# Fused adaLN block: TensorE fed with zeros in the first two gaps, loads and small modulation work reordered

## The diff under test

- GpSimd first clears the first 128x512 block of `sq_hi` (2 KB a partition), which nothing uses before slot 0. TensorE multiplies it by itself into half of `fc_ps`, 14 times before modulation group 0 and 11 times between the first transposes of x and the values of tile 0. Nothing reads these sums.
- The load of the value, query and gate weights moves from ScalarE's queue to SyncE's, behind modulation group 0, and the tokens of tile 1 move ahead of the vectors and of modulation group 1.
- On TensorE modulation group 1 moves behind the values of tile 0.
- On VectorE the low part of h of tile 1 moves behind the y statistics of tile 0. `one_plus(SCALE_B)` moves behind z and the first step of the norm of x of tile 2, `hold_from_zero(GAIN_B)` and the division by the steps behind the low part of z.
- On ScalarE `modulate_x` of tile 2 moves ahead of the gate of tile 1.

```diff
--- before.py
+++ after.py
@@ -153,6 +153,8 @@
         pair = [psum("pair0"), psum("pair1")]
         fc_ps = psum("fc_ps")
         drive = psum("drive")
+
+        idle_hi = sq_hi[:, 0, :]
         block = ctx.enter_context(nc.Block())
@@ -184,6 +186,7 @@
             sem, ("fc_summed", "relu_ready", "sq_ready", "sq_hi_ready", "sq_lo_ready"))
         last_lo_ready = sem("last_lo_ready")
         half_done = sem("half_done")
+        idle_zero = sem("idle_zero")
         half_normed = sem("half_normed")
         proj_done, spike_step, drive_read, result_ready = map(
             sem, ("proj_done", "spike_step", "drive_read", "result_ready"))
@@ -289,9 +292,10 @@
             load_tokens(0, 0)
             load_modulation(0)
+            sp.dma_start(raw_qvg.rearrange("p (k n) -> p k n", k=H), w_qvg_t).then_inc(qvg_in, 16)
+            load_tokens(1, 1)
             sp.dma_start(per_channel[:, :, :], vectors).then_inc(vectors_in, 16)
             load_modulation(1)
-            load_tokens(1, 1)
             sp.dma_start(raw_wo.rearrange("p (k n) -> p k n", k=H), w_o_t).then_inc(wo_in, 16)
             sp.dma_start(raw_fc.rearrange("p (k n) -> p k n", k=H), w_fc_t).then_inc(fc_in, 16)
             sp.wait_ge(by_token_normed, 1)
@@ -352,6 +356,7 @@
         @block.gpsimd
         def _(pool):
+            nc.gpsimd.memset(idle_hi.bitcast(F32), 0.0).then_inc(idle_zero, 1)
             nc.gpsimd.memset(ident[:, :], 0.0).then_inc(ident_zero, 1)
             nc.gpsimd.memset(minus_half[:, :], -0.5).then_inc(consts_ready, 1)
             nc.gpsimd.memset(eps[:, :], EPS).then_inc(consts_ready, 1)
@@ -423,7 +428,6 @@
         @block.scalar
         def _(act):
             act.dma_start(c_sb[:, :, :], c_t).then_inc(c_in, 16)
-            act.dma_start(raw_qvg.rearrange("p (k n) -> p k n", k=H), w_qvg_t).then_inc(qvg_in, 16)
             def weight_high(arrived, raw, hi):
                 act.wait_ge(arrived, 16)
@@ -569,8 +573,8 @@
             affine_y(-2)
             z_high(-1)
+            modulate_x(-1, 1)
             gating(-1)
-            modulate_x(-1, 1)
             h_high(-1)
             act.wait_ge(mod_ready, 3)
             modulate_m(-1, 1)
@@ -881,21 +885,21 @@
             q_times_state(-2, 0)
             stats_settled("x", -2)
             moments_of("x")
-            h_low(-2)
             stats_of("y", -2, 0)
             stats_settled("y", -2)
             moments_of("y")
+            h_low(-2)
             modulation_sums(2)
             normalise_by_token("y", -2, 0)
             scan(-1, 1)
+            gated(-1)
+            centre("x", -1, 1, 1, halves=H)
             then(one_plus(SCALE_B))
+            scale("x", -1, 1, halves=H)
+            z_low(-1)
             then(hold_from_zero(GAIN_B))
             gain_b_per_step().then_inc(mod_ready, 1)
-            gated(-1)
-            centre("x", -1, 1, 1, halves=H)
-            z_low(-1)
-            scale("x", -1, 1, halves=H)
             dve.wait_ge(z_lo_ready, 1)
             q_times_state(-1, 1)
             dve.wait_ge(mod_ready, 2)
@@ -1085,14 +1089,21 @@
                         project(s, k)
+            def keep_busy(count):
+                for _ in range(count):
+                    nc.tensor.matmul(half(fc_ps, 1), idle_hi[:, 0:P], idle_hi, start=True, stop=True)
+
+            pe.wait_ge(idle_zero, 1)
+            keep_busy(14)
             pe.wait_ge(c_act_ready, 1)
             modulation(0)
             pe.wait_ge(consts_ready, 3)
             turn_back("x", 0)
-            modulation(1)
+            keep_busy(11)
             pe.wait_ge(w_lo_ready, 1)
             values(-2, 0)
+            modulation(1)
             turn_back("x", 1)
             queries(-2, 0)
             pe.wait_ge(mod_ready, 2)
```

## The program it belongs to

```python
mod = (silu(c) @ wmod).reshape(8, 6, 1, -1)
sa, ca, ga, sb, cb, gb = (mod[:, i] for i in range(6))
ga, gb = (sign_or_plus(g) * maximum(abs(g), 0.25) for g in (ga, gb))

h = layernorm(x) * (1 + ca) + sa
q, v = h @ Wq.T, h @ Wv.T
state = decay_scan(v, decay)                  # along the tokens of a sequence
y = layernorm(q * state) * ln_gamma + ln_beta
z = y * silu(h @ Wg.T)
x = x + ga * (z @ Wo.T)

m = layernorm(x) * (1 + cb) + sb
drive = square(relu(m @ W_fc.T)) @ W_proj.T   # 256 -> 1024 -> 256
x = x + gb * spikes_in_5_steps(drive) / 5     # count of spikes, by thresholds
```

## Where the time went without the edit

| | before |
|---|---|
| median of 3 runs | 612.72 us (611.8 to 612.97) |
| profiled execution | 612.71 us, span 610.9 us |
| granted TensorE clock, mean | 0.996 of full speed |
| TensorE busy | 590.7 us, 97% of the span |
| VectorE busy | 504.8 us, 83% |
| ScalarE busy | 370.5 us, 61% |
| GpSimd busy | 263.9 us, 43% |
| chain that ended last | TensorE 84%, VectorE 6%, DMA 3% |

### Profiler output for the unedited kernel

One profiled execution on the slowest core, in us unless ns is written; L12 is line 12 of the kernel. 1 busy time (PEld: TensorE's weight loads), 2 busy tenths in 40 slices (PEclk: granted clock), 3 DMA queues, 4 the chain that ended last, 5 costly groups with the idle time before them and its releaser, 6 DMA issues.

```text
span 610.9 us, 8167 instructions
## 1 busy us (share of the span) xinstructions
PE 590.7 (97%) x2664; PEld 479.8 (79%) x2664; DVE 504.8 (83%) x872; ACT 370.5 (61%) x546; POOL 263.9 (43%) x235
## 2 busy tenths in 40 slices
PE   4979999999999999999999999999999999999995
PEld 4856878888888888888888888888888887888873
DVE  4888789798988979888797989889798886948397
ACT  3433775765747576574757657475765747657570
POOL 1453644534444453443445344444534443443460
PEclk9999999999999999999999999999999999999998
DMA  9322151332516124250522325052242403010000
GB/s 348 135 104 104 35 174 69 74 135 71 173 35 163 78 71 135 69 172 35 155 86 69 137 69 172 35 143 98 71 136 69 139 35 104 35 36 22 13 35 34
DMA packets 27828, 59.16 MB, mean 97 GB/s; under 512 B 13216, under 2 KB 13216, under 8 KB 27552
## 3 DMA queue, kind: packets, MB, share of 16 engines
q1 hardware_dynamic: 27520, 58.11, 29.7%
q10 hardware_dynamic: 288, 0.79, 0.3%
HBM read 50.34 MB, written 8.56 MB: 96 GB/s over the span
## 4 chain that ended last, share of the span: by engine, by line
PE 84%; DVE 6%; DMA 3%; POOL 1%; issue 1%; ACT 0%; SPq 0%
PE fc_ps L939 28%; PE drive L981 26%; PE pair L939 25%; PE pair L946 4%; DMA rows_y<-stat_rows_y 2%; DMA stat_rows_y<-moments_y 1%; DVE by_token L685 1%; DVE state L704 1%; DMA stat_rows_m<-moments_m 1%; DVE stats_y L639 0%; DVE spikes L784 0%; DVE stats_m L639 0%; DVE y L660 0%; DVE y L667 0%; DVE m_lo L741 0%
## 5 line engine op out<-in xcount | busy, mean ns | idle before, releaser
L374 POOL TENSOR_TENSOR sq_lo<-hidden_f,sq_hi 128x512 fp32r<-128x512 f32 x126 | 174.1, 1388 | 191.8 <-ACT sq_hi L445 189.7
L435 ACT ACTIVATE hidden_f<-fc_ps 128x512 f32<-128x512 f32 x128 | 76.1, 595 | 77.1 <-PE fc_ps L939 76.9
L981 PE MATMUL drive<-sq_hi,proj_hi 128*128 128x512 f32 x256 | 103.1, 403 | 0.1
L939 PE MATMUL fc_ps<-m_hi,fc_hi 128*128 128x512 f32 x256 | 102.8, 402 | 0.0
L981 PE MATMUL drive<-sq_lo,proj_hi 128*128 128x512 f32 x256 | 101.5, 396 | 0.0
L939 PE MATMUL fc_ps<-m_hi,fc_lo 128*128 128x512 f32 x256 | 101.5, 396 | 0.0
L981 PE MATMUL drive<-sq_hi,proj_lo 128*128 128x512 f32 x256 | 101.4, 396 | 0.0
L445 ACT ACTIVATE sq_hi<-hidden_f 128x512 fp32r<-128x512 f32 x128 | 80.8, 633 | 6.0 <-DVE hidden_f L765 2.2
L441 ACT ACTIVATE hidden_f<-hidden_f 128x512 f32<-128x512 f32 x124 | 78.3, 633 | 6.2
L939 PE MATMUL fc_ps<-m_lo,fc_hi 128*128 128x512 f32 x256 | 81.0, 398 | 0.9 <-DVE m_lo L741 0.9
L696 DVE SCALAR_TENSOR_TENSOR spikes<-drive,spikes 128x1024 f32<-128x1024 f32 x60 | 73.2, 1220 | 1.1
(11 more groups left out here) (117 smaller groups left out, 981.4 us busy)
## 6 DMA issues: line engine op xcount, KB each, us to landing
xt<-x_tok SPq DMA_DIRECT2D x16, 512.0 KB, 5.7
xc<-x_ch SPq DMA_DIRECT2D x16, 512.0 KB, 7.0
out_ch<-result SPq DMA_DIRECT2D x15, 512.0 KB, 2.7
h<-x_ch SPq DMA_DIRECT2D x14, 512.0 KB, 6.3
rows_x<-stat_rows_x SPq DMA_DIRECT2D x14, 512.0 KB, 4.8
rows_m<-stat_rows_m SPq DMA_DIRECT2D x14, 512.0 KB, 4.0
rows_y<-stat_rows_y SPq DMA_DIRECT2D x13, 512.0 KB, 4.2
hidden_f<-w_mod SPq DMA_DIRECT2D x3, 512.0 KB, 6.4
```

The source lines that it names most:

```text
L374: nc.gpsimd.tensor_tensor(sq_lo[:, k, :], sq[:, k % SQ, :], sq_hi[:, k, :].bitcast(F32), ALU.subtract).then_inc(sq_lo_ready, 1)
L435: nc.scalar.activation(relu[:, k % RELU, :], half(fc_ps, k % 2), ACT.Relu).then_inc(relu_ready, 1)
L939: last = nc.tensor.matmul(out, w[:, columns:columns + P], x, start=i == 0, stop=i == n - 1)
L981: last = nc.tensor.matmul(half(drive, j), w[:, k, j * P:(j + 1) * P], x[:, k, :], start=k == 0 and i == 0, stop=k == F - 1 and i == 2)
```

## A guess before measuring

TensorE, 97% busy from tile 0's hidden layer on, was the bound, so only an earlier start could win. Front and late-order savings put tile 1's y statistics at 43 us, 4 us won, all kept: 608.6 us, range 606.8 to 610.8.

## Measured

About level: a run takes 0.39% more time than it did.

Over 6 runs each the kernel took 614.28 us (613.91 to 615.8) against 612.12 us (611.8 to 612.97) before: a ratio of 1.0039, interval 1.0024 to 1.0053. It became slower by about 2.2 us. The profiled execution took 613.91 us, with a span of 612.1 us.

The account below looks back on a forecast made before the run.

Parts of the forecast that it names:

- Earlier values of tile 0: Opening stretch on TensorE: full pace lets the values start near 12.7 to 13.3 us instead of 16.1.
- The wait for the low part of h: At tile 0's values on TensorE: they may wait some 0.6 us for the low part of h.
- Net about 2.2 us at the queries: TensorE, tile 0: earlier values, less 1.85 us for the moved modulation group, net about 2.2 us at the queries.
- Late orders: VectorE: y statistics skip low h (1.23 us), z skips gain arithmetic (some 3 us); attention output near 38, not 42.71 us.
- The gain arithmetic's first step: VectorE, ahead of tile 0's z: this step alone takes 1.23 us, and z no longer follows it.
- the 1.23 us saved ahead of the y statistics: VectorE: the y statistics no longer follow the low part of h, 1.23 us.
- That what is won or lost at the y statistics of tile 1 is kept to the end: Tile 1's y statistics to kernel end: 4 us won at the statistics, all kept.
- The rival that was named for a slower kernel: Zeros lose pace, later projection load delays values, moved arithmetic hits tile 1's path: 614 us; slower by over 0.2%, chance 0.04.
- The 4 us: Tile 1's y statistics start at 43 us instead of 47.01: 4 us won, all kept to the end.

## Review

### Why the prediction was wrong

The prediction was 608.6 us, about 4 us faster, with a range of 606.8 to 610.8 us; the kernel became 2.2 us slower, 614.28 against 612.12 us.

**The main cause.** The change brings GpSimd's 4.50 us subtraction for the low part of the hidden weights into VectorE's token-by-token normalisation of tile 1, and VectorE stands still until GpSimd is done. One of its four instructions took 4604 ns instead of 410 ns, the normalisation 5.58 us instead of 1.38 us, and TensorE stood still for 2.95 us behind it. With nothing added to the change but a wait that holds GpSimd back until the normalisation is over, the ratio to the kernel before went from 1.0039 to 0.9973, from a loss to a gain. And with the same meeting made in the kernel before, by rounding the hidden weights ahead of the output weights, so that GpSimd started 0.46 us earlier, the normalisation took 5.61 us and that kernel became 0.27% slower. The Trainium skill, page "SBUF — State Buffer", section "Who interferes with whom", says that VectorE's `tensor_scalar` can run in a mode that takes the SBUF ports it shares with GpSimd, and that the second of the two then waits for the whole instruction of the first. The trace agrees: the held instruction was a `tensor_scalar`, and the next one began at 21.6 us, where GpSimd's subtraction ended (21.57 us).

**How the change came to it.** Two moves added up. The first transposes come earlier, so ScalarE is done with h earlier (at 13.08 instead of 15.68 us) and rounds the hidden weights as soon as they land, at 15.07 instead of 16.10 us; GpSimd can start at 17.07 instead of 18.07 us. Meanwhile GpSimd's small addition ahead of the normalisation took 1.09 us instead of 0.20 us, because VectorE's low part of h (1.19 us from 14.09 us) ran just then (with the zero matmuls left out it came first, and took 0.20 us); so the normalisation began only 0.4 us earlier than before (16.47 against 16.85 us). Without the 25 zero matmuls ScalarE and GpSimd were late enough again (the subtraction started at 18.63 us), the normalisation took 1.38 us, and the kernel was level with the one before (1.0007).

**Point by point.**

- Earlier values of tile 0, from zero matmuls that raise TensorE's pace: right. They were forecast for 12.7 to 13.3 us and came at 13.22 us. The 16 small matmuls took 1.92 instead of 3.56 us and the first transposes 1.06 instead of 1.95 us. The wait for the low part of h was forecast at 0.6 us and was 0.94 us.
- "Net about 2.2 us at the queries" (the earlier values less the moved modulation group): this is the step that failed. The sum had no term for VectorE's normalisation of tile 1, so it counted on it being ready before TensorE needed it, and did not ask what GpSimd's earlier start would overlap. TensorE waited 2.95 us for it, and the queries started at 23.72 us instead of 21.18 us, 2.5 us late instead of 2.2 us early. After TensorE's idle stretch the granted clock stood at 0.50, the 1.2 GHz level, from 22 to 24 us, which cost about 0.9 us in the transposes alone (1.97 against 1.06 us at full pace). The 2.2 us were also too much by themselves: with GpSimd kept out of the way the queries started at 20.29 us, 0.9 us early.
- Late orders (y statistics ahead of the low part of h, z ahead of the gain arithmetic): oversized. They were to bring the part of the 4 us that the front does not, about 1.8 us, and the attention output was to start near 38 us; it started at 43.90 us. Part of that is the lateness from the front; but put alone on the kernel before, these orders gave 0.9991, with an interval that holds 1, and the stretch from the queries of tile 0 to the y statistics of tile 1 took 25.92 instead of 25.83 us. Two prices in the sum were wrong. The gain arithmetic's first step was counted at 1.23 us, but that was itself a hold by GpSimd: the same step took 0.17 us once it stood elsewhere, and the hold met z's steps instead. TensorE then waited 1.66 us for the low part of z, since VectorE's steps ahead of it took 1.26 and 1.80 us beside GpSimd's work on h, instead of 0.28 and 0.68 us. And the 1.23 us saved ahead of the y statistics was in part given back, since the low part of h in its new place stretched GpSimd's small addition from 0.20 to 1.09 us.
- That what is won or lost at the y statistics of tile 1 is kept to the end: nearly so by the medians. These statistics and the hidden layer of tile 0 started 2.53 us later, and the median rose by 2.2 us. The two profiled executions differ by 1.2 us.
- The rival that was named for a slower kernel (zeros that do not hold the pace, a late projection load, the gain arithmetic on tile 1's path) had the sign right and a time of 614 us near the measured one, but by luck: it did not have the cause. The zeros did hold the pace through the small matmuls (1.92 us). The projection load did land later, 7.23 us after its issue, and ScalarE began with those weights at 9.16 instead of 6.39 us, yet with it still in place the kernel that kept GpSimd waiting was faster than the one before.
- The 4 us: a gain was there, though not by the steps of the sum. With GpSimd held back until VectorE's gain A arithmetic was over as well, the change gave a ratio of 0.9946, an interval of 0.9925 to 0.9967 (610.95 against 613.66 us, 2.7 us by the medians). But the y statistics of tile 1 started at 45.66 us there, not at the forecast 43 us: 1.35 us early, not 4. The trace does not say where the rest of the gain in time comes from. With GpSimd held back only until the normalisation was over, the subtraction met the gain A arithmetic and stretched one step on 16 elements a partition from 0.17 to 2.32 us. What was missing from the sum was the time that GpSimd's instructions take from VectorE's.

How the loss splits between the collision itself and the clock behind it stays open. In the kernel before with the collision made, the clock did not fall and the loss was 0.27%; with the whole change it fell and the loss was 0.39%, but in that kernel the earlier values were gained as well. Each is told by one profiled execution.

### What to carry to other kernels

When a change moves one engine's work forward, check what its successors on other engines will now overlap, and above all whether a long GpSimd instruction can start inside a VectorE group that others wait for. Here that mattered for `tensor_scalar` and for products and sums of two SBUF operands, and not for VectorE's scans or its product with an operand in PSUM. In the trace, two rows whose ends touch and one instruction ten times its siblings' length are the sign. If the GpSimd result is not needed soon, tie its start to the end of the critical VectorE step: one wait turned 1.0039 into 0.9973 here. A price read from a row needs the same look: a step on 16 elements that takes 1.23 us, where its neighbours take 0.17 us, is a hold, and moving it moves the hold. And treat a near miss in the trace of before (a normalisation that ends at 18.23 us, a subtraction that starts at 18.07 us) as a condition that the change can break.

### What the runs showed of the hardware

- The size of the held instruction did not matter. A VectorE `tensor_scalar` on 16 elements a partition took 2.32 us instead of 0.17 us behind the same GpSimd subtraction. VectorE's scans, which read one operand from PSUM, took 2.32 us for two in the same stretch (18.30 to 20.62 us, with GpSimd busy from 18.46 us), and 2.32 us as well where GpSimd was idle. With the subtraction moved to 22.34 us, VectorE's product of q from PSUM and state ran beside it (23.49 us) in its usual 1.21 us.
- It works the other way round too: GpSimd's addition on 4 elements a partition took 1.09 us beside VectorE's subtraction of two SBUF operands and 0.20 us without it.
- The zero matmuls do not run at the same pace each time. The 14 took 5.01 us in one profile, 5.44 and 6.09 us in others, and the 11 behind the first transposes 2.75, 3.56 and 4.25 us; in the run with 4.25 us the mean granted clock from 7 to 13 us was 0.78.
- In the kernel before, the granted clock reads 1.00 in the window from 7 to 13 us, while the modulation matmuls ran at half pace (3.56 us against 1.85 us). The length of a known instruction was the better witness there. The Trainium skill, page "TensorE: Matmul & The Clock Gate", section "Seeing it yourself", warns that the clock events in a trace were seen to be unreliable on trn2. The trace agrees: a reading of 1.00 stood beside 3.56 us for matmuls that took 1.85 us later on.
